# Holding the gathers of expert rows for row tiles 4 to 7 until the first two inner tiles of the second layer are made

**Profile.** How to read it: one execution, slowest core, us unless ns; L and a number is a source line. 1 busy time by engine, 2 the same in 40 slices (tenths; PEclk the granted TensorE clock), 3 DMA queues, 4 the chain that set the end, 5 groups by cost and what they waited for, 6 DMA issues and landing times.

```text
span 603.0 us, 10969 instructions
## 1 busy us (share of the span) xinstructions
PE 499.9 (83%) x3895; PEld 406.9 (67%) x3895; DVE 501.4 (83%) x980; ACT 361.6 (60%) x769; POOL 243.5 (40%) x206
## 2 busy tenths in 40 slices
PE   2016765989999999999848999999999999847793
PEld 1003323567788878888618999999999999723562
DVE  4999998679988888987454979989999979759994
ACT  3344355678877778877307466575457545647772
POOL 3244255545444535540455069633415150073012
PEclk9999898999999999999969999999999999968898
DMA  8400002100140000000159799899887946022001
GB/s 225 191 1 1 1 0 78 63 2 2 51 134 2 1 1 11 25 3 2 54 174 369 257 334 296 219 313 195 321 308 251 359 137 149 26 80 61 10 19 44
DMA packets 36530, 71.87 MB, mean 119 GB/s; under 512 B 5275, under 2 KB 21915, under 8 KB 36219
## 3 DMA queue, kind: packets, MB, share of 16 engines
q10 hardware_dynamic: 15280, 40.77, 20.6%
q1 hardware_dynamic: 18123, 22.26, 11.1%
q0 software_dynamic: 3072, 8.14, 5.6%
HBM read 66.03 MB, written 5.12 MB: 118 GB/s over the span
## 4 chain that ended last, share of the span: by engine, by line
PE 62%; DVE 22%; issue 5%; ACT 4%; DMA 4%; POOL 2%; SPq 1%; POOLq 0%; DVEq 0%; ACTq 0%
PE pw L464 12%; PE pb L464 9%; PE pt L723 7%; PE pb L723 7%; PE sc L723 7%; PE sc L528 6%; PE po L464 4%; PE pt L539 3%; DVE areg L1345 2%; DVE areg L1343 2%; DVE areg L1361 2%; DVE wreg L1394 1%; DMA wreg<-in_L_ffn_w 1%; DVE rs L1809 1%; DVE areg L1354 1%
## 5 line engine op out<-in xcount | busy, mean ns | idle before, releaser
L1963 POOL TENSOR_TENSOR breg<-breg,con 128x512 f32<-128x512 f32 x34 | 43.2, 1272 | 87.4 <-ACT breg L971 87.4
L464 PE MATMUL pb<-areg,wreg 128*128 128x512 f16 x234 | 59.0, 390 | 14.2 <-ACT breg L971 6.4
L979 ACT ACTIVATE breg<-breg,mx 128x128 f32<-128x128 f32 (+1 forms) x128 | 56.5, 445 | 3.2 <-DVE mx L1491 3.2
L464 PE MATMUL pw<-areg 128*128 128x256 f16 x406 | 56.5, 272 | 0.8 <-ACT areg L1183 0.8
L1135 ACT CAST areg<-areg 128x512 f16<-128x512 f32 (+1 forms) x46 | 25.8, 563 | 47.1 <-DVE areg L1746 42.6
L723 PE MATMUL pb<-areg,wreg 128*128 128x128 f32 x448 | 52.8, 275 | 0.6 <-ACT areg L1115 0.6
L723 PEld LDWEIGHTS pb<-areg,wreg 128*128 128x128 f32 x448 | 51.3, 192 | 1.0 <-issue 0.8
L723 PE MATMUL pt<-areg,wreg 128*128 128x128 f32 x424 | 49.9, 275 | 1.3 <-DMA wreg<-in_L_ffn_w 1.3
L528 PE MATMUL sc<-areg,breg 128*128 128x128 f32 (+1 forms) x256 | 48.6, 334 | 1.6 <-POOL breg L1958 1.2
L723 PEld LDWEIGHTS pt<-areg,wreg 128*128 128x128 f32 x424 | 48.5, 192 | 1.6 <-DMA wreg<-in_L_ffn_w 1.5
L723 PE MATMUL sc<-areg,wreg 128*128 128x128 f32 x416 | 48.9, 275 | 0.0
(11 more groups left out here) (268 smaller groups left out, 1264.5 us busy)
## 6 DMA issues: line engine op xcount, KB each, us to landing
wreg<-in_L_ffn_w ACTq DMA_DIRECT2D x40, 896.0 KB, 8.5
wreg<-in_L_ffn_w SPq DMA_DIRECT2D x14, 896.0 KB, 8.8
ys_dram<-areg ACTq DMA_DIRECT2D x23, 128.0 KB, 6.6
wreg<-in_L_ffn_wq SPq DMA_DIRECT2D x1, 2048.0 KB, 9.7
wreg<-in_L_ffn_wo SPq DMA_DIRECT2D x1, 2048.0 KB, 8.3
areg<-in_fside_BxSxS ACTq DMA_DIRECT2D x4, 256.0 KB, 5.3
x_in<-in_x SPq DMA_DIRECT2D x4, 256.0 KB, 5.3
h_dram<-areg SPq DMA_DIRECT2D x8, 128.0 KB, 1.7
```

The source lines that it names most:

```text
L464: last = nc.tensor.matmul(bank, w(a), m(b), start=first and k == 0, stop=final and k == 2)
L979: last = nc.scalar.activation(pr[:, parity, b, o:o + w], pr[:, parity, b, o:o + w], ACT.Exp, bias=mx[:, parity, k:k + 1], scale=-1.0, accu ...
L1963: G.tensor_tensor(t2[:, parity, :].rearrange("p (b n) -> p b n", b=2), t2[:, parity, :].rearrange("p (b n) -> p b n", b=2), rope_sin.rearr ...
```

**Starting point.**

| what | value |
|---|---|
| time, median of 3 runs | 607.29 us (603.72 to 607.9) |
| profiled execution | 604.8 us, its span 603.0 us |
| PE busy | 499.9 us (83%) |
| DVE (VectorE) busy | 501.4 us (83%) |
| ACT (ScalarE) busy | 361.6 us (60%) |
| POOL (GpSimd) busy | 243.5 us (40%) |
| the chain that ended last | PE 62%, DVE 22%, issue 5%, ACT 4%, DMA 4%, POOL 2% |

**Task.**

```python
# end of layer 0
for e in range(E):
    we = jnp.sum(gates * (top_idx == e), axis=-1)
    ye = jax.nn.silu(ht @ w1[e]) * (ht @ w3[e]) @ w2[e]
    out = out + we[:, None] * ye
...
x = x + _L0_ffn_ref(...)
# layer 1: x + _L1_ffn_ref(_L1_cond_ref(x, ...), ...)
qx, sx, sc = _reorder_quantize_x(xf, up_reorder_index)
g = _qlinear(qx, sx, sc, w_gate, up_reorder_index, out_idx=down_reorder_index)
u = _qlinear(qx, sx, sc, w_up, up_reorder_index, out_idx=down_reorder_index)
t = jax.nn.silu(g) * u
qt, st, sct = _reorder_quantize_x(t, down_reorder_index)
y = _qlinear(qt, st, sct, w_down, down_reorder_index)
```

**Patch.** GpSimd's loop over the groups waits, ahead of group 3 (tiles 4 and 5), until `inner_ready` is 1, and ahead of group 4 (tiles 6 and 7) until it is 2. Nothing else is changed; the number of gathers, their order and what they move stay.

```diff
             for g in range(len(GROUPS)):
+                if g >= 3:
+                    pool.wait_ge(s["inner_ready"], g - 2)
                 gather_group(g)
             for i in range(NT):
                 add_input(i)
```

**Forecast.** VectorE's fixed order was taken to bound the stretch: gathers starting 4.5 us later, against some 2.1 us of slack, gave +2.4 to +3.5 us, with nothing getting shorter. Predicted 610.1 us, range 606.4 to 613.5.

**Outcome.** The edit cost 1.0% of the run time.

| kernel | median | range | ratio to before (95% interval) |
|---|---|---|---|
| before | 604.47 us (10 runs) | 603.66 to 607.9 | |
| changed | 611.89 us (10 runs) | 609.77 to 612.2 | 1.0104 (1.0084 to 1.0124) |

What follows compares the result with a forecast made beforehand.

Steps and rivals of the forecast that it cites:

- The eight held gathers start about 4.5 us later: Gathers of groups 3 and 4: the first waits for the first inner tile, starting at 544.3 us, 4.5 us later.
- The second wait costs nothing: Wait ahead of group 4: no cost, as the second inner tile is ready before group 3's four gathers have been issued.
- A slack of about 2.1 us: Before the change, the last gather lands at about 551.3 us and its adds start at about 553.4: some 2.1 us spare.
- The eighth gather is issued 8.75 us after the first: Held gathers keep their pace of one per 1.25 us, so the eighth starts at 553.1 us and lands at 555.9.
- the adds are 2.4 us late, 3.5 at most: VectorE's adds for group 4: rows come 2.4 us late; a slow first issue after the pause could make that 3.5.
- TensorE may add one or two us: Tile 2's products: if the longer pause brings the slower clock, one or two more us follow.
- the likeliest case: Whole kernel: +2.4 to +3.5 us from group 4's late rows, predicted at 610.1 us; within 1% had chance 0.84.
- Everything behind moves along: Rounding of tiles 2 and 3, next products and third inner tile shift with group 4's adds; only 0.24 us idle there.
- The inner tiles might come sooner without gathers beside them: Vector operations of the first two tiles, if slowed by gathers before, get faster: kernel about 605 us; faster by over 1%: 0.02.

**Why the prediction was right in direction and range, and what it sized too small.**

The main cause of the measured loss is that the last pair of row tiles (6 and 7) gets its gathered rows about 3.5 us after VectorE wants them, and that this wait lets TensorE pause so long that its clock halves for the next tile's products, which adds about 2 us. The changed kernel took 611.89 us against 604.47, a ratio of the means of 1.0104 (1.0084 to 1.0124), or 6.3 us. Ahead of tile 2's products TensorE runs 16 idle matmuls on zeros, whose results nobody reads. With 35 instead of 16 to bridge the pause the kernel took 609.04 us, where the changed kernel beside it took 611.2 and the unchanged one 605.16: what the bridge leaves, 3.6 us by the ratio of 1.0059, is the late landing. With these matmuls left out of the unchanged kernel, gathers untouched, the ratio was 1.0033 (1.001 to 1.0055).

Point by point:

- *The eight held gathers start about 4.5 us later, when the first inner tile is written.* Right: counted from VectorE's first adds of expert rows, the first of them moved from 6.14 us (539.79 - 533.65) to 10.79 (549.27 - 538.48), 4.65 us. With this wait as the only one the kernel took 609.94 us, ratio 1.0081, a stage as long as with both.
- *The second wait costs nothing.* Right beside the first: the fifth held gather followed the fourth after the usual 0.30 us.
- *A slack of about 2.1 us takes a part, and tiles 4 and 5 are in time.* Right: their adds did not wait. With only tiles 6 and 7 held, 2.8 us of idle GpSimd became 0.82 us of waiting on VectorE.
- *The eighth gather is issued 8.75 us after the first, and the adds are 2.4 us late, 3.5 at most.* The upper end was met for another reason than the one that was given. The first issue after the pause was not slow (0.94 us), and the last landing was not long (2.70 us, 561.78 - 559.08). But in their later place three gathers took 1.62, 1.22 and 1.07 us to issue instead of 0.95: the first of these lies beside VectorE's rounding of the first inner tile, the second beside the multiplication and the reduction that follow, the third beside the adds. From the first issue to the eighth it was 9.81 us (559.08 - 549.27). That VectorE's work is what held them up is not shown. The later start, the slower issues (9.81 - 8.75) and the slack, 4.65 + 1.06 - 2.1, give 3.6 us; the adds came 3.53 us late (23.30 - 19.77).
- *TensorE may add one or two us, if the longer pause brings the slower clock.* This term was mis-sized in the sum, and it is the one that failed: it was named as a possibility and left out of the likeliest case (+2.8 us). The idle matmuls had ended when the late rows were still on their way, TensorE stood 4.41 us, the granted clock was 0.50, and the products took 2.53 and 2.55 us instead of 1.37 and 1.36. The way from the start of the last adds to the third inner tile grew by 2.36 us (9.27 - 6.91), by 1.59 in a second profile; 2.2 us came back over six runs when the pause was bridged, of which the profiles put some 1.5 ahead of the third inner tile and the rest into the last down products. The trace of the kernel before shows the 16 matmuls (5.30 us) and a pause of 0.82 us behind them: a delay longer than that pause, in front of an engine kept busy by a fixed number of matmuls, had to be priced as likely.
- *Everything behind moves along.* Right in the kernel's first profile: from the third inner tile to the end it was 42.65 us against 42.67. In a second one it was 43.81, since the last down products ran slow.
- *The inner tiles might come sooner without gathers beside them.* They did not: from the first adds to the first inner tile (L1842) it was 9.56 us before (543.21 - 533.65) and 9.57 after (548.05 - 538.48).

So the direction held, and 611.89 us lies in the range of 606.4 to 613.5, but the forecast change of +2.8 us was less than half of the 6.3 us measured. That the range held was in part luck: it was laid around 607.29 us, the median of three runs, and ten runs gave 604.47. The same range around that median would end at 610.7 us (604.47 + 613.5 - 607.29), below what was measured. The loss lies close to 1%, 1.0104 here and 1.0092 (1.0071 to 1.0113) in a second set of runs, and both intervals hold 1%; most of the chance (0.84) had been put on less than that.

**What to carry to other kernels.**

Holding back a transfer brought nothing here, as no other work got faster by it: the delay of 5.7 us first used up 2.1 us of slack, and the rest came out as waiting. Where an engine's clock is kept up by filler work, count the filler in microseconds against the longest gap that it has to bridge. A change that widens the gap can pay twice, as here: 3.5 us for the wait and about 2 for the slow work behind it.

**What the runs showed of the hardware.**

- The same 16 filler matmuls took 5.30 us in the kernel before and 3.62 us with the wait ahead of tiles 6 and 7 only; the granted clock between 550 and 553 us was 0.58 in the former and 1.00 in the latter. A fixed number of them therefore bridges a varying time, and a slip of 0.82 us in the gathered rows was enough there for a TensorE pause of 3.47 us and gate products of 2.53 us.
- GpSimd needed 0.94 to 0.98 us to issue most gathers and 1.86 us for the first of the stage. Beside VectorE's rounding of an inner tile (L1817 and L1818, 128x704, two operands in SBUF) an issue took 1.50 to 1.62 us in seven profiles; in the kernel before, where it began half-way through, it took 1.26. An issue that began beside the multiplication of 128x512 (L1825, also two operands) took 1.22 or 1.23. In the changed kernel the long issue ends at 554.63 us and VectorE's next operation starts at 554.65; in the kernel before the one of 1.26 us ends at 549.80, and VectorE's next operation starts at 549.82. Under the adds (L1801), which have two operands too, an issue took 0.94 to 1.07 us. The Trainium skill ("SBUF — State Buffer", section "Who interferes with whom") says that a VectorE instruction with two SBUF inputs contends with a GpSimd instruction that reads SBUF. The rows of the rounding fit this, those of the adds fit it less, and no run here put a gather beside the one and the other with all else equal, so the cause stays open.
- In the second profile of the changed kernel and in that of the kernel with the wait ahead of tiles 4 and 5 alone, the last two groups of down products ran slow as well (L827 and L806: 1.87 and 1.91 us in the former, 1.03 and 1.04 in the kernel's first profile), at a granted clock of 0.50 from 600 to 606 us in both, where the first profile had 1.00. It lengthened the end by about 1.1 us. This comes and goes with the same code; its cause was not looked for.
